# Expert weights through DRAM, gates first, and one probability-stationary head in a transformer block

**Profile.** The page is one execution under the profiler, slowest core; times in us unless marked ns, Lnnn a source line. Parts: engine busy times, 40 slices in busy tenths (PEclk is TensorE's granted clock), DMA queues, the critical chain, the costliest instruction groups (busy, mean ns, idle before and its releaser), DMA issues.

```text
span 100.9 us, 1896 instructions; the slowest of 8 cores (99.2 to 100.9 us)
## 1 busy us (share of the span) xinstructions
PE 93.2 (92%) x680; PEld 67.8 (67%) x680; DVE 63.0 (62%) x179; ACT 54.8 (54%) x127; POOL 45.9 (46%) x57
## 2 busy tenths in 40 slices
PE   5987997988999999899999989999999999999980
PEld 2246665545769734566576557963899899999970
DVE  0452687879613494479979813155289757988761
ACT  4324454875851113454599776013877689888500
POOL 6910690545999003999999999200007000000000
PEclk9999999999998557999999999966999999999999
DMA  1589999871000410006000000000000000000001
GB/s 39 97 188 319 284 288 254 259 236 80 15 6 0 148 60 3 0 0 211 0 0 0 6 0 0 0 6 0 0 0 0 0 0 0 10 0 0 0 0 52
DMA packets 3481, 6.46 MB, mean 64 GB/s; under 512 B 640, under 2 KB 2064, under 8 KB 3472
## 3 DMA queue, kind: packets, MB, share of 16 engines
q1 hardware_dynamic: 3184, 6.24, 21.4%
q10 hardware_dynamic: 288, 0.10, 0.4%
HBM read 6.21 MB, written 0.13 MB: 63 GB/s over the span
## 4 chain that ended last, share of the span: by engine, by line
PE 65%; DVE 12%; ACT 6%; DMA 6%; issue 4%; POOL 2%; SPq 1%; DVEq 0%; ACTq 0%; POOLq 0%
PE bank L835 11%; PE bank L1160 7%; PE bank L1013 6%; DMA w_qk<-in_w_qk 6%; PE bank L1118 6%; PE bank L865 5%; PE bank L929 4%; PE bank L995 4%; PE bank L943 3%; PE bank L868 3%; ACT probs L446 2%; PE bank L1087 2%; PE bank L927 2%; PE bank L1137 2%; POOL probs L352 2%
## 5 line engine op out<-in xcount | busy, mean ns | idle before, releaser
L835 PE MATMUL bank<-warm 128*128 128x512 bf16 (+3 forms) x70 | 21.8, 427 | 1.1 <-DVE warm L547 1.1
L446 ACT ACTIVATE probs<-bank 128x384 f32<-128x384 f32 (+1 forms) x30 | 14.8, 542 | 6.8 <-PE bank L940 4.1
L331 POOL TENSOR_TENSOR W_low<-W,W_high 128x1024 fp32r<-128x1024 f32 x7 | 16.5, 2358 | 0.5
L329 POOL TENSOR_TENSOR W_high<-W,one 128x1024 fp32r<-128x1024 f32 x7 | 13.3, 1894 | 5.5 <-DMA W<-in_experts 5.5
L835 PEld LDWEIGHTS bank<-warm 128*128 128x128 bf16 x70 | 8.7, 128 | 9.0 <-issue 5.3
L518 ACT ACTIVATE probs<-bank,cols 128x256 f32<-128x256 f32 x32 | 13.4, 468 | 2.1 <-PE bank L1118 1.8
L760 DVE TENSOR_TENSOR k_stack<-probs,q_stack 128x512 fp32r<-128x512 f32 x14 | 10.0, 720 | 3.4 <-ACT q_stack L525 3.2
L628 DVE TENSOR_REDUCE peak<-bank 128x2 fp32r<-128x512 f32 x16 | 10.4, 686 | 1.7 <-PE bank L929 1.5
L623 DVE TENSOR_REDUCE block_peak<-bank 128x3 f32<-128x384 f32 x16 | 8.2, 551 | 1.3 <-PE bank L927 1.3
L419 ACT ACTIVATE low_part_q<-bank,cols 128x256 fp32r<-128x256 f32 x8 | 4.5, 566 | 7.2 <-PE bank L865 7.1
L1160 PE MATMUL bank<-q_stack,W_high 128*128 128x256 f32 x28 | 8.2, 292 | 0.2 <-DVE k_stack L760 0.2
(11 more groups left out here) (165 smaller groups left out, 201.1 us busy)
## 6 DMA issues: line engine op xcount, KB each, us to landing
W<-in_experts SPq DMA_DIRECT2D x7, 512.0 KB, 11.3
w_qk<-in_w_qk SPq DMA_DIRECT2D x1, 512.0 KB, 13.1
W_first<-in_experts SPq DMA_DIRECT2D x1, 512.0 KB, 13.2
w_qk<-in_w_qk SPq DMA_DIRECT2D x1, 384.0 KB, 6.9
wmod<-in_L_wmod SPq DMA_DIRECT2D x1, 256.0 KB, 8.0
rows_bc<-in_rows SPq DMA_DIRECT2D x1, 132.0 KB, 6.9
x_in<-in_x SPq DMA_DIRECT2D x1, 128.0 KB, 3.1
wmod<-in_L_wmod SPq DMA_DIRECT2D x1, 128.0 KB, 3.7
```

The costliest lines, as they stand in the source:

```text
L329: pool.tensor_tensor(W_parts[0][:, e - 1, :], landed, one[:, 0:1].to_broadcast([P, WIDE]), ALU.mult).then_inc(w_high, 1)
L331: pool.tensor_tensor(W_parts[1][:, e - 1, :], landed, W_parts[0][:, e - 1, :], ALU.subtract).then_inc(w_low, 1)
L446: act.activation(p[:, 0:width], ps[:, 0:width], ACT.Exp, scale=SCALE).then_inc(cols_free, 1)
L835: pe.matmul(ps[:, 0:P * m], warm[:, :], warm[:, None, :].to_broadcast([P, m, P]), start=True, stop=True)
```

**Starting point.**

- time, median of 3 runs: 104.61 us (102.05 to 104.77)
- the profiled execution's own time: 102.63 us
- its span, from first to last instruction: 100.9 us
- TensorE busy: 93.2 us (92%)
- VectorE (DVE) busy: 63.0 us (62%)
- ScalarE (ACT) busy: 54.8 us (54%)
- GpSimd (POOL) busy: 45.9 us (46%)
- DMA: 6.46 MB, mean 64 GB/s

**Reference program.**

```python
h = layernorm(x) * (1 + ca) + sa                      # modulation from silu(c) @ wmod
x = x + ga * (causal_attention(h) @ Wo + bo)          # 16 heads of 8 channels, 256 tokens
f = layernorm(x) * (1 + cb) + sb
f2 = f + attention(layernorm(f) * g1 + b1_) @ w_o + b_o
h = layernorm(f2) * g2 + b2_
topv, topi = top_k(h @ gate_w + gate_b, 2)            # 8 experts
ew = sum(one_hot(topi, 8) * softmax(topv))            # [tokens, 8]
hid = relu(h @ W1[e] + b1[e])                         # every expert, 128 -> 512
moe = sum_e ew[:, e] * (hid @ W2[e] + b2[e])
x = x + gb * (f2 + moe)
```

**Patch.**

- The expert weights `ew` go to a DRAM tensor by DMA and come back by a second DMA that writes all 256 x 8 of them to each of the 128 partitions; the products with `expert_rows`, their ACT copies and the table are gone. `ew` is transposed unsplit for the bias product.
- The gate products stand ahead of expert 0's up products, in the bank `turn_bank`, and the exponential of the routing stands after the first ReLU.
- Down products rotate over four banks instead of three.
- The first three heads of the last group are computed like the other groups, with values stationary (A3, copy y3, T3, n3); only head 15 keeps probabilities stationary (L0, L1, with normalization z0), 3 products in layer 0 and 4 in layer 1.
- The last expert's second pair of hidden blocks is rounded by ACT and its first by DVE, the reverse of the others. Orders and counts of dummy products are other ones.

```diff
-WARM = {"start": 39, "shift": 4, "silu": 2, "hT0": 16, "v": 8, "end0": 1, "wo0": 1, "x1": 15, "stats1": 17,
-        "f": 3, "stats2": 13, "h1": 9, "end1": 2, "wo1": 3, "xf2": 19, "stats3": 1, "h3": 5}
+WARM = {"start": 38, "shift": 3, "silu": 1, "hT0": 6, "v": 2, "end0": 14, "wo0": 11, "x1": 21, "stats1": 20,
+        "f": 5, "stats2": 16, "h1": 1, "end1": 3, "wo1": 5, "xf2": 26, "stats3": 1, "h3": 14}
...
-    "R13 R12 S2 T0 W4 R15,C8,R14,C9 A1 C10 C11 S3 T1 W3 C12 C13 A2 C14,C15 W3 T2 L13 L14 L12 L15",
+    "R12 S2 T0 W3 W1 R15,R14,C8,C9 A1 C10 C11 S3 W5 T1 C13,C12 A2 C14 C15 W3 T2 A3 W3 L0 T3 W3 L1",
...
-    "q0 k0 x0 x1 q1 k1 x2 x3 x4 x5 q2 k2 x7 x6 x8 x9 q3 x11 k3 x10 x13 x12 n0 x14 x15 n1 y2 n2 n3",
+    "q0 k0 x0 x1 q1 k1 x2 x3 q2 x4 x5 k2 x6 x7 x8 x9 q3 x11 k3 x10 x13 x12 x15 x14 n0 y1 n1 y2 n2 y3 n3 z0",
...
-        up_bank, down_bank = bank[0:4], (bank[4], bank[5], bank[7])
+        up_bank, down_bank = bank[0:4], (bank[4], bank[5], bank[7], bank[6])
...
+            sp.wait_ge(ew_done, 2)
+            sp.dma_start(ew_dram.rearrange("(t p) e -> p t e", p=P), ew[:, :, 0:E]).then_inc(ew_out, 16)
+            sp.wait_ge(ew_out, 16)
+            sp.dma_start(ew_bc[:, :, :].rearrange("p t e -> p (t e)"),
+                         ew_dram.rearrange("t e -> (t e)")[None, :].to_broadcast([P, T * E])).then_inc(ew_bc_in, 16)
...
             def weigh(e):
                 dve.wait_ge(down_full, e + 1)
-                dve.wait_ge(ew_bc_done, e // 2 + 1)
-                dve.tensor_tensor(weighted[:, e, :], down_bank[e % DOWN][:, 0:T], ew_bc[:, e, :], ALU.mult).then_inc(weighted_done, 1)
+                if e == 0:
+                    dve.wait_ge(ew_bc_in, 16)
+                dve.tensor_tensor(weighted[:, e, :], down_bank[e % DOWN][:, 0:T], ew_bc[:, :, e], ALU.mult).then_inc(weighted_done, 1)
...
             for e in range(1, E):
                 lows(e, 0)
+                if e == E - 1:
+                    accumulate(e - 2)
                 lows(e, 1)
...
-            def last_values(L, n, tq):
...
+            def last_values(L, tq):
+
+                if tq == 0:
+                    pe.wait_ge(half_done, L + 1)
                     pe.wait_ge(rows_free, L * HEADS + HEADS)
-                c = n % GH
+                else:
+                    pe.wait_ge(cols_free, L * HEADS + HEADS)
                 keys = range(tq + 1) if L == 0 else range(NT)
                 for t in keys:
                     at = T if L == 0 and t == 1 else T * t + P * tq
-                    p = probs[:, n % RING, :, :].rearrange("p t q -> p (t q)")[:, at:at + P]
-                    ins = pe.matmul(row_bank[tq][:, 32 * c:32 * c + HD + 1], p, v_pad[L][:, t, n, 0:HD + 1],
+                    p = probs[:, LAST % RING, :, :].rearrange("p t q -> p (t q)")[:, at:at + P]
+                    ins = pe.matmul(row_bank[tq][:, 0:HD + 1], p, v_pad[L][:, t, LAST, 0:HD + 1],
                                     start=(t == 0), stop=(t == keys[-1]))
...
             def first_up():
-                pe.wait_ge(W_landed[0], 16)
+                pe.wait_ge(late_in, LATE)
                 keep_clock(WARM["h3"])
                 pe.wait_ge(h3_done, NT)
+                for t in range(NT):
+                    ins = pe.matmul(gate_bank[:, E * t:E * (t + 1)], h3[:, P * t:P * (t + 1)], gate_w[:, :], start=True, stop=True)
+                ins.then_inc(gate_full, 1)
+                pe.wait_ge(W_landed[0], 16)
                 for j in range(NJ):
                     pe.matmul(up_bank[j][:, 0:T], W_first[:, P * j:P * (j + 1)], h3[:, :], start=True, stop=True).then_inc(up_full, 1)
...
-            def spread_weights(m):
-
-                pe.wait_ge(ewT_done, 1)
...
-                for n in range(2):
-                    ins = pe.matmul(turn_bank[:, T * n:T * (n + 1)], expert_rows[:, 2 * m + n, :], ewT[:, :], start=True, stop=True)
-                ins.then_inc(ew_bc_full, 1)
```

More of the change, by code:

```diff
@@ L67, with y_counts @@
 PE_POS, ACT_POS, DVE_POS = ([positions(order) for order in orders] for orders in (PE_ORDER, ACT_ORDER, DVE_ORDER))
-Y_STEPS = GROUPS + 1
+def y_counts(order):
+    counts, n = {}, 0
+    for token in order.split():
+        for step in {"n": (token,), "z": ("z0", "z1")}.get(token[0], ()):
+            n += 1
+            counts[step] = n
+    return counts
+Y_AT = [y_counts(order) for order in DVE_ORDER]
+Y_STEPS = GROUPS + 2
+LAST = HEADS - 1
 def heads_of(g):
@@ L433, in exps @@
                 act.wait_ge(cols_full, L * HEADS + PE_AT[L][f"C{n}"])
[L434 to L441, removed]
+                group = (n - RING) // GH
+                if n >= RING and PE_POS[L][f"A{group}"] > PE_POS[L][f"C{n}"]:
+                    act.wait_ge(av_full, L * GROUPS + group + 1)
                 p = probs[:, n % RING, :, :].rearrange("p t q -> p (t q)")
                 ps = col_bank[n % 2]
-                if ACT_AT[L][f"e{n}"] < HEADS:
+                if n < LAST:
                     width = T + P if L == 0 else 2 * T
@@ L457, in y_out @@
             def y_out(L, g):
-                done = L * (GROUPS - 1) + g
+                done = L * GROUPS + g
                 act.wait_ge(av_full, done + 1)
-                if done >= 2:
+                if g >= 2 and PE_POS[L][f"T{g - 2}"] > PE_POS[L][f"A{g}"]:
                     act.wait_ge(y_full, done - 1)
@@ L519, in relus @@
                                    bias=cols[:, NV + e * NJ + j:NV + e * NJ + j + 1]).then_inc(hid_done, 1)
-                    if j == 1 and e:
+                    if e == 0 and j == 0:
+                        act.wait_ge(ew_step, 2)
+                        act.activation(t_exp[:, :, :], t_dif[:, :, :], ACT.Exp).then_inc(t_exp_done, 1)
+                    last = e == E - 1
+                    if e and j == (NJ - 1 if last else 1):
+                        js = slice(2, 4) if last else slice(0, 2)
                         if e > 2:
                             act.wait_ge(down_full, e - 1)
-                        act.wait_ge(hid_done, e * NJ + 2)
-                        act.activation(hid_p[e % 2][0][:, 0:2, :], hb[:, 0:2, :], ACT.Copy).then_inc(high0_done, 1)
+                        act.wait_ge(hid_done, e * NJ + js.stop)
+                        act.activation(hid_p[e % 2][0][:, js, :], hb[:, js, :], ACT.Copy).then_inc(high_done, 1)
             for e in range(E):
                 relus(e)
-                if e == 0:
-                    act.wait_ge(ew_step, 2)
-                    act.activation(t_exp[:, :, :], t_dif[:, :, :], ACT.Exp).then_inc(t_exp_done, 1)
                 if e == 2:
@@ L625, in row_max @@
                 else:
-                    if leads(DVE_AT[1], "x", n):
+                    if g >= 2 and PE_POS[L][f"S{g - 2}"] > PE_POS[L][f"R{n}"]:
                         dve.wait_ge(shift_full, L * GROUPS + g - 1)
@@ L633, in join_peaks, with y_out @@
                 dve.wait_ge(rows_free, last_of(DVE_AT[0], "x", heads_of(g)))
-                if g >= 2:
+                if g < 2:
+                    dve.wait_ge(shift_zeroed, 4)
+                elif PE_POS[0][f"S{g - 2}"] > max(PE_POS[0][f"R{n}"] for n in heads_of(g)):
                     dve.wait_ge(shift_full, g - 1)
-                else:
-                    dve.wait_ge(shift_zeroed, 4)
                 dve.tensor_reduce(peak[g % 2][:, :, :, SHIFT].rearrange("p t c -> p c t"),
                                   block_peak[g % 2][:, :, :].rearrange("p c (t b) -> p c t b", t=NT), AX.X, ALU.max).then_inc(peak_done, 1)
-            def last_y_out(L):
-                g = GROUPS - 2
-                done = L * (GROUPS - 1) + g
+            def y_out(L, g):
+                done = L * GROUPS + g
@@ L645, in last_y_out @@
                 dve.wait_ge(av_full, done + 1)
-                dve.wait_ge(y_full, done - 1)
+                if g >= 2 and PE_POS[L][f"T{g - 2}"] > PE_POS[L][f"A{g}"]:
+                    dve.wait_ge(y_full, done - 1)
                 dve.tensor_copy(y_sb[done % 2][:, :], av_bank[:, 0:T]).then_inc(y_sb_done, 1)
             def y_normalize(L, g):
-                done = L * Y_STEPS + DVE_AT[L][f"n{g}"]
-                dve.wait_ge(y_full, L * (GROUPS - 1) + g + 1)
-                ps = q_bank[:, 0:T].rearrange("p (t c w) -> p t c w", t=NT, c=GH)
@@ L654, in y_normalize @@
[L654 to L668, removed]
+                heads = GH if g < GROUPS - 1 else GH - 1
@@ new lines, in y_normalize @@
+                dve.wait_ge(y_full, L * GROUPS + g + 1)
+                ps = q_bank[:, 0:T].rearrange("p (t c w) -> p t c w", t=NT, c=GH)[:, :, 0:heads, :]
+                inverse = y_inv[L][:, g, :, 0:heads, :]
+                dve.reciprocal(inverse, ps[:, :, :, HD:HD + 1]).then_inc(y_inv_done, 1)
+                dve.wait_ge(y_inv_done, L * Y_STEPS + Y_AT[L][f"n{g}"])
+                dve.tensor_tensor(y_norm[L][:, :, GH * g:GH * g + heads, :], ps[:, :, :, 0:HD],
+                                  inverse.to_broadcast([P, NT, heads, HD]), ALU.mult).then_inc(y_done, 1)
```

(53 more changed lines are left out.)

80 lines of the change are left out of this document (27 added, 53 removed), and 6 rows, old and new, of the table PE_ORDER.

**Forecast.** TensorE was taken to bound every stretch touched, starved by DVE work its own results release. Terms 1.3 + 0.8 + 0.6 + 0.9 + 0.4 + 0.2 = 4.2 us off 102.6 gave 98.4, taken as 98.8 us, range 96.8 to 101.8.

**Outcome.** Run time went down by 3.7%.

| | before | after |
|---|---|---|
| time, median of 10 runs | 103.0 us (101.94 to 104.77) | 99.13 us (97.86 to 99.58) |
| ratio | | 0.9631, 95% interval 0.9568 to 0.9694 |
| span of the profiled execution | 100.9 us | 97.8 us |
| mean granted clock, core by core | 0.947 to 0.983 | 1.000 on most, 0.983 on the slowest |
| DVE busy | 62% | 66% |

A forecast was written before the change was run, and what follows sets the result against it.

The forecast's parts named there:

- an allowance of 0.4 us: Whole kernel: 98.8 us taken instead of the summed 98.4, because the tuned dummy counts move too.
- the last group of heads: End of each layer's attention: fewer nine-column probability-stationary products take 1.3 us off layer 1 and 0.8 off layer 0.
- The clock: After the last groups and between layers: wide products keep 2.4 GHz longer, dummy products stop delaying transposes, 0.6 us.
- The feared cost of 14 more dummy products: Between the layers: 14 more dummy products run at 1.2 GHz for 1.5 us more, part of the slower case.
- Spreading off TensorE: Expert loop: four spreading steps, each holding TensorE for 0.23 us, go away, 0.9 us in all.
- a shorter tail and four banks: Experts: four banks and a shorter tail give 0.2 us.
- Gates first: Ahead of expert 0: DVE's weight chain starts 2 us earlier, buying only the 0.4 us TensorE waited at the first split.
- The broadcast: Expert weights: 1 MB takes 4.6 us at 230 GB/s, landing near 82 us, about when DVE first weighs.
- The way to a slower kernel: Expert loop and layer gap: store and broadcast three times as long, half-clock dummies, near 105 us; slower by over 2% 0.07.

The follow-up runs named there:

- the attention part alone: Kernel before with one probability-stationary head per layer, new orders and all new dummy counts, experts as before: 98.97 us, ratio 0.9637.
- the expert part alone: Kernel before with weights spread through DRAM, gates first, four output banks and last expert's roundings swapped, attention and dummy counts untouched: 103.17 us against 103.08.

**Why the prediction was right, and which of its terms were not.**

The forecast was 98.8 us; measured were 99.13 us and a ratio of 0.963, that is 3.8 us of 103.0. The forecast came from 4.2 us of gain, taken off 102.6 us, less an allowance of 0.4 us for dummy counts that move too, to which no step gives a price.

**The main cause is the last group of heads.** With the last groups, the orders and the dummy counts changed and the experts left as before, the kernel took 98.97 us and had a ratio of 0.9637, the whole gain. (Against executions of the kernel before that never fell to the 0.81 clock described below it is about 0.965.) The prediction gave this part 2.7 of its 4.2 us (1.3 and 0.8 for the two layers, 0.6 for the clock). Measured from the first query projection to the last transposes of the attention output, layer 0 lost 0.72 us. Layer 1 lost 1.0 us on cores of equal clock (25.44 to 24.41), where 1.3 was expected. The mechanism was right: products with the probabilities stationary, nine columns wide, at 0.91 us per head (3.64 us for four) gave way to wide ones at 0.35 (1.06 us for three). For layer 1 the step that failed is a sum: the prediction's own prices, 3.64 less 0.8, 0.5 and 1.3 us, leave 1.04 us, and it wrote 1.3. One by one, the wide products cost 1.06 us where 0.8 was priced; head 15 and the copy, transposes and normalization together added 1.68 (2.18 us from the end of the wide products to the last transpose, against 0.50 from the end of the nine-column ones before), where 1.8 was priced, since head 15's two times 0.51 us lie beside that chain. For layer 0 the same prices leave only 0.2 us of the 2.8 that its 24 nine-column products took (0.73 and 2.08 us on core 1). There 0.8 was forecast and 0.72 measured because wide products, head 15 and chain cost only 2.15 us instead of 2.6, a difference that the prediction does not contain; that this term came true was luck.

**The clock was worth more than forecast.** Before, the granted clock fell to 1.2 GHz around the end of the nine-column products, in both layers on seven cores and in the second on the eighth, for 3.4 or 6.8 us. After, it stays at 2.4 GHz there on all eight. That is 0.3 us in the gap between the layers and 0.4 us between the second attention and the input of the experts, at the median, where 0.6 was expected in all; and the cores whose clock fell early lose up to a further 1.0 us inside layer 1 (26.49 against 25.44 us), which the metric, the slowest core, counts. The feared cost of 14 more dummy products between the layers at half clock never came, as there was no half clock. With the old counts put back into the new structure the medians of all these stretches stayed the same, so it is the products themselves that hold it on most cores. But 12 of 32 core executions then still had a mean clock such as stretches at half clock leave, against none of 32 with the higher counts and the old experts. As one slow core is enough to set the time, the counts matter too.

**Spreading off TensorE: right, then partly taken back.** Four times 0.23 us of products that spread the tokens' weights over the partitions were to give 0.9 us, a shorter tail and four banks 0.2 more. From DVE's first multiplication of an expert's output by these weights (the first weighing) to the first result only 0.72 us came. The missing part became a new wait, which the prediction hadn't seen: the tile that the DMA broadcasts has tokens outside and experts inside, so a weighing reads every eighth element, and takes 643 instead of 417 ns on DVE. With the same operation reading neighbouring elements it took 416 ns, and the stretch went from 14.04 to 13.32 us on a core at full clock. Before the change it was 14.76 us, so without the stride this step gives 1.44 us, more than the 1.1 us of its forecast. Seven weighings times 0.23 us are 1.6 us more for DVE, of which 0.7 us reached the end: with neighbouring elements DVE stands idle for only 1.3 of 13 us of the loop, and with the stride for 0.2, so that it became the pace of the loop.

**Gates first: the step failed, though the number came out.** The prediction said that an earlier start of the routing buys the 0.4 us for which the first split made TensorE wait. The stretch from the input of the experts to the first weighing did shrink by 0.42 us, but with the gate products put back behind expert 0 it stayed at 12.93 us. So their place is worth nothing, and that the number came out was luck. What the trace shows in its place is a shorter DVE chain: without the two steps that split the expert weights, it took 2.32 instead of 2.74 us from the logits to the first split. No run put these two steps back alone.

**The broadcast was in time.** 4.6 us were expected from the rate of an expert load; it took 4.6 to 6.2 us on the eight cores, and on core 0, where it took 6.1, it landed 1.4 us before DVE asked for it. The way to a slower kernel needed three times as long.

**Why the total came out.** The experts gave 1.1 us where 1.5 was forecast, and layer 1 1.0 where it was 1.3; the clock gave 0.7 at the median where 0.6 was forecast, and up to 1.0 us more on cores whose clock fell early. At the median these stretches add up to 3.8 us, not to 4.2, and the allowance of 0.4 us happens to cover the difference. That is luck.

**Why the expert part adds so little to the time.** At equal clock it gives 1.1 us: over all executions the median span of the cores with a mean clock over 0.99 was 95.7 us with the whole change and 96.7 us with the attention part alone. Yet the slowest cores spanned 96.1 to 97.8 and 97.0 to 97.4 us. Two things stand between. One core in 7 of 12 executions had a mean clock of 0.98; in the one whose trace was kept it fell to 1.2 GHz in the start, where TensorE, after six dummy products instead of 16, was idle for 1.5 us because the first query weights came late, and it lost 1.4 us in layer 0. The fall and its place are in the trace; that the shorter run of dummy products brings it is argued, not shown, since a run with 16 and its control both lacked it. And on two of the three chips of the experiments the clock fell to 0.81 inside the expert loop, on 81% and 82% of core executions of the expert part alone against 14% and 11% of the kernel before; there the expert part gained nothing (103.17 against 103.08 us and, with the broadcast moved out of the loop, a ratio of 1.0063). On the second of these chips the whole change had this clock on 20 of 48 core executions and took 99.4 us against 102.21, a gain of 2.7% instead of 3.7. On a third chip that never showed it, the expert part, with its gates late, had 0.9898. The broadcast is not what draws this clock: moved out of the loop, it left the share of the whole change as it was (25 of 64). The expert part makes it more frequent: on the first of the chips the kernels that had this part showed it on 26 of 32, 16 of 40 and 12 of 32 core executions, the kernel before on 8 of 56, and the attention part alone on none of 32. What in the expert part does so is open.

**What to carry to other kernels.**

Products with few columns cost twice here: 0.11 us each, as long as the load of their stationary 128x128 tile, and the clock of what came behind them. Look at the granted clock of the stretch after them before pricing a restructuring. When work moves from a full engine to a DMA, look at the layout it arrives in, since the consumer pays for a stride at every use: here 0.23 us seven times, of which 0.7 us reached the end. And before an order is credited with a gain, count the instructions that went away in the same edit.

**What the runs showed of the hardware.**

- A DVE operation on 128x256 f32, one operand in PSUM, took 417 ns with the SBUF operand in neighbouring elements and 643 ns with elements 32 bytes apart.
- 32 products of nine columns, each with its own stationary 128x128 f32 tile, took 3.64 us, and the loads of these tiles 3.65.
- A granted clock of 0.81, beside 0.50 and 1.00, came 6 to 9 us after the input of the experts was made and stayed until the products ended. It makes the stretch from there to the result 28.6 us instead of 26.97 in the changed kernel and came mostly on pairs of neighbouring cores. The same kernel had it on none of 96 core executions in one comparison and on 20 of 48 in another.
- A 1 MB broadcast of 8 KB to 128 partitions took 4.5 to 6.6 us from its issue, and the 8 KB store ahead of it 1.6 to 1.7 us.
